# Rows by half, image and group, and row transfers of 32 and 64 rows, in a Fourier layer on one core

### Which function is being tuned?

```python
def reference(x, w1, w2):                       # x: (16, 128, 128, 32)
    return x + conv(gn(x), w1, w2)

def gn(v, eps=1e-05):                           # 32 groups of one channel: per image and channel
    m = jnp.mean(v, axis=(1, 2)); s = jnp.var(v, axis=(1, 2))
    return (v - m) / jnp.sqrt(s + eps)

def conv(x, w1, w2):
    xc = jnp.transpose(x, (0, 3, 1, 2))
    scale = sqrt(H * W)
    ft = jnp.fft.rfft2(xc, axes=(-2, -1)) / scale
    w1c = w1[..., 0] + 1j * w1[..., 1]
    w2c = w2[..., 0] + 1j * w2[..., 1]
    ft[:, :, :32, :32]  = einsum('bctq,dctq->bdtq', ft[:, :, :32, :32], w1c)
    ft[:, :, -32:, :32] = einsum('bctq,dctq->bdtq', ft[:, :, -32:, :32], w2c)
    out = jnp.fft.irfft(ft, n=W, axis=-1) * scale      # along W only
    return jnp.transpose(out, (0, 2, 3, 1))
```

### Which lines change?

In a step's 128 partitions the order was half, group (the four rows), image; now it is half, image, group. The transposes of `to_modes` put the products in that order, with a permutation matrix of 128 columns more in the table of constants. `low_rows` is now laid out by half, row, image, without padding. An image's low rows go out in two transfers of 32 rows, where there were eight of 8; a step's rows come in two transfers of 64 rows, where there was one of 128, and go out in two of 64, where there were eight of 16.

```diff
@@ -47,7 +47,6 @@
 NU = M2 // KQ
 BDN = 4
 DGE_RING = 1024
-PAD = 1024
 NXC = 4
 BDW = G4 * B
 WN = 2 * M2 * RI * C
@@ -88,11 +87,14 @@
         minus_eye[p, p % C] = -1.0
     cos_both = np.concatenate([cos_rhs, cos_rhs], 1)
     sin_both = np.concatenate([sin_rhs, -sin_rhs], 1)
-    both = np.concatenate([along_h, hilbert, cos_both, sin_both, back2, np.eye(P), minus_eye], 1)
+    by_image = np.zeros((P, P))
+    for s, g, b in np.ndindex(2, G4, B):
+        by_image[s * LOW + g * B + b, s * LOW + b * G4 + g] = 1.0
+    both = np.concatenate([along_h, hilbert, cos_both, sin_both, back2, np.eye(P), minus_eye, by_image], 1)
     return np.ascontiguousarray(both.astype(np.float32))
 
 
-NCONST = H + W + 2 * MODE + 2 * MODE + 2 * W + P + C
+NCONST = H + W + 2 * MODE + 2 * MODE + 2 * W + P + C + P
 
 
 def build(nc, x, w, tables, out):
@@ -104,16 +106,15 @@
         def sem(name):
             return ctx.enter_context(nc.semaphore(name))
 
-        STEP = P * PIX + PAD
-        low_rows = nc.dram_tensor("low_rows", [NI, STEP], F32, kind="Internal").ap()
+        low_rows = nc.dram_tensor("low_rows", [2, M1, B, PIX], F32, kind="Internal").ap()
 
 
         const = sb("const", NCONST)
         cut, at = [], 0
-        for n in (H, W, 2 * MODE, 2 * MODE, 2 * W, P, C):
+        for n in (H, W, 2 * MODE, 2 * MODE, 2 * W, P, C, P):
             cut.append(const[:, at:at + n])
             at += n
-        along_h, hilbert, cos_both, sin_both, back2, eye, minus_eye = cut
+        along_h, hilbert, cos_both, sin_both, back2, eye, minus_eye, by_image = cut
 
         spec = sb("spec", NI * ROW2)
         work = sb("work", WORK)
@@ -244,10 +245,7 @@
                     if i == 0:
                         sp.dma_start(image(out, b)[lo:hi], X[b % XS][lo:hi]).then_inc(x_out[b % XS][i], 16)
                     else:
-                        for g in range(G4):
-                            row = ((i - 1) * G4 + g) * B + b
-                            sp.dma_start(low_rows[:, row * PIX:(row + 1) * PIX],
-                                         X[b % XS][lo + g * NI:lo + (g + 1) * NI]).then_inc(x_out[b % XS][i], 16)
+                        sp.dma_start(low_rows[i - 1, :, b], X[b % XS][lo:hi]).then_inc(x_out[b % XS][i], 16)
 
             def reload(b):
                 k = b % XS
@@ -255,23 +253,22 @@
                 sp.dma_start(X[k], image(x, b)).then_inc(x_in[k], XIN)
 
             def stored(b):
-                for i, piece in enumerate(x_out[b % XS]):
-                    sp.wait_ge(piece, (16, 16 * G4, 16 * G4)[i] * (b // XS + 1))
+                for piece in x_out[b % XS]:
+                    sp.wait_ge(piece, 16 * (b // XS + 1))
 
             def load_weights(n):
                 sp.dma_start(work[:, RAW_AT[n % 4]:RAW_AT[n % 4] + WN], w[n]).then_inc(w_in[n % 4], 16)
 
             def load_rows(n):
-                src = low_rows[n, 0:P * PIX].rearrange("(p x) -> p x", p=P)
-                sp.dma_start(L[n % LS], src).then_inc(l_in[n % LS], 16)
+                for s in range(2):
+                    src = low_rows[s].rearrange("(g n) b x -> n b g x", n=NI)[n]
+                    sp.dma_start(L[n % LS][s * LOW:(s + 1) * LOW], src).then_inc(l_in[n % LS], 16)
 
             def store_rows(n):
                 sp.wait_ge(cor_added, NG * (n + 1))
                 for s in range(2):
-                    for g in range(G4):
-                        part = slice(s * LOW + g * B, s * LOW + (g + 1) * B)
-                        dst = out[:, s * (H - M1) + NI * g + n].rearrange("b w c -> b (w c)")
-                        sp.dma_start(dst, L[n % LS][part]).then_inc(l_out[n % LS], 16)
+                    dst = out.rearrange("b (j g n) w c -> j n b g (w c)", g=G4, n=NI)[3 * s, n]
+                    sp.dma_start(dst, L[n % LS][s * LOW:(s + 1) * LOW]).then_inc(l_out[n % LS], 16)
 
             for b in range(XS):
                 load(b)
@@ -295,10 +292,10 @@
                 if n >= 1:
                     store_rows(n - 1)
                 if n >= 2 and n + 1 < NI:
-                    sp.wait_ge(l_out[(n - 2) % LS], 16 * 2 * G4 * ((n - 2) // LS + 1))
+                    sp.wait_ge(l_out[(n - 2) % LS], 16 * 2 * ((n - 2) // LS + 1))
                     load_rows(n + 1)
             for s in range(LS):
-                sp.wait_ge(l_out[s], 16 * 2 * G4 * len(range(s, NI, LS)))
+                sp.wait_ge(l_out[s], 16 * 2 * len(range(s, NI, LS)))
 
         @block.gpsimd
         def _(pool):
@@ -522,7 +519,7 @@
             def correct(n, m):
                 half, unit = m % 2, m // 2
                 if m == 0:
-                    dve.wait_ge(l_in[n % LS], 16 * (n // LS + 1))
+                    dve.wait_ge(l_in[n % LS], 16 * 2 * (n // LS + 1))
                 dve.wait_ge(cor_done, NG * n + m + 1)
                 rows = Lcw[n % LS][:, unit * 2 * CG + half:(unit + 1) * 2 * CG:2, :]
                 nc.vector.tensor_tensor(rows, bank[6 - unit % 2 * 2 + half][:, :].rearrange("p (c w) -> p c w", w=W), rows,
@@ -642,7 +639,7 @@
                     for d in range(4):
                         dp = 4 * j + d
                         last = nc.tensor.transpose(bank[4 + j % 2][:, d * P:(d + 1) * P], MB[:, dp * P:(dp + 1) * P],
-                                                   eye)
+                                                   by_image)
                     last.then_inc(y_done, 1)
 
             def to_rows(n, unit):
```

### Where does the old version spend its time?

How to read it: one execution, slowest core, us unless ns; L and a number is a source line. 1 busy time by engine, 2 the same in 40 slices (tenths; PEclk the granted TensorE clock), 3 DMA queues, 4 the chain that set the end, 5 groups by cost and what they waited for, 6 DMA issues and landing times.

```text
span 529.1 us, 12883 instructions
## 1 busy us (share of the span) xinstructions
PE 446.8 (84%) x4992; PEld 391.5 (74%) x4992; DVE 374.5 (71%) x673; ACT 377.7 (71%) x994; POOL 301.2 (57%) x313
## 2 busy tenths in 40 slices
PE   0789999999999999999999999957858889888750
PEld 0678888878888888878888888756757778777740
DVE  3647696696696796786886963627367899887880
ACT  1789888878888788787798788493837788776200
POOL 3266967967868769669669668980413553240000
PEclk9999999999999999999999999986969999998975
DMA  8910474765765756756647747646599899999967
GB/s 351 435 46 0 133 261 100 271 224 130 264 213 161 260 175 197 256 147 226 256 100 272 262 102 273 252 112 244 182 429 370 276 278 347 287 257 263 262 146 159
DMA packets 10188, 118.75 MB, mean 224 GB/s; under 512 B 2832, under 2 KB 2832, under 8 KB 2960
## 3 DMA queue, kind: packets, MB, share of 16 engines
q1 hardware_dynamic: 10128, 117.93, 68.0%
HBM read 67.58 MB, written 50.33 MB: 223 GB/s over the span
## 4 chain that ended last, share of the span: by engine, by line
PE 51%; DVE 21%; ACT 14%; issue 5%; DMA 4%; SPq 2%; POOL 1%; DVEq 0%; ACTq 0%
DVE work L454 10%; PE bank L570 9%; PE bank L583 8%; ACT work L405 7%; PE bank L556 5%; PE bank L655 5%; PE bank L630 5%; PE bank L601 5%; PE bank L602 4%; PE bank L632 4%; PE bank L644 3%; ACT bd L387 3%; DVE work L528 3%; SPq L249 2%; DMA ubuf<-low_rows 2%
## 5 line engine op out<-in xcount | busy, mean ns | idle before, releaser
L454 DVE TENSOR_TENSOR work<-bank,work 128x512 f32<-128x512 f32 x128 | 140.7, 1169 | 49.1 <-PE bank L556 48.9
L405 ACT ACTIVATE work<-bank,mb 128x128 f32<-128x128 f32 x512 | 158.2, 491 | 19.8 <-PE bank L570 17.9
L570 PEld LDWEIGHTS bank<-const,bd 128*128 128x128 f32 x1024 | 127.5, 194 | 17.8 <-issue 15.9
L570 PE MATMUL bank<-const,bd 128*128 128x128 f32 x1024 | 134.8, 278 | 2.8 <-ACT work L405 2.8
L441 ACT ACTIVATE bd<-spec 32x256 f32<-32x256 f32 x256 | 106.2, 415 | 42.7 <-PE bank L632 39.2
L364 POOL TENSOR_TENSOR ubuf<-work,mb 128x512 f32<-128x512 f32 x64 | 82.4, 1288 | 44.0 <-issue 40.8
L317 POOL TENSOR_SCALAR bd<-work 128x512 f32<-128x512 f32 x64 | 74.8, 1169 | 32.7 <-PE bank L570 27.1
L460 DVE BATCH_NORM_STATS2 mb<-work 128x6 f32<-128x256 f32 x256 | 87.3, 435 | 8.4 <-DMA work<-x_in_dram 8.4
L556 PE MATMUL bank<-const,ubuf 128*128 128x128 f32 x512 | 80.3, 290 | 14.6 <-DVE work L454 12.2
L556 PEld LDWEIGHTS bank<-const,ubuf 128*128 128x128 f32 x512 | 66.2, 196 | 26.6 <-issue 26.5
L365 POOL TENSOR_TENSOR ubuf<-work,mb 128x512 f32<-128x512 f32 x64 | 82.5, 1289 | 0.0
(11 more groups left out here) (47 smaller groups left out, 512.1 us busy)
## 6 DMA issues: line engine op xcount, KB each, us to landing
work<-x_in_dram SPq DMA_DIRECT2D x16, 2048.0 KB
out_dram<-work SPq DMA_DIRECT2D x16, 1024.0 KB, 5.4
low_rows<-work SPq DMA_DIRECT2D x128, 128.0 KB
work<-w_dram SPq DMA_DIRECT2D x8, 2048.0 KB, 8.3
work<-low_rows SPq DMA_DIRECT2D x5, 2048.0 KB, 13.3
out_dram<-work SPq DMA_DIRECT2D x40, 256.0 KB, 5.0
ubuf<-low_rows SPq DMA_DIRECT2D x3, 2048.0 KB, 11.5
out_dram<-ubuf SPq DMA_DIRECT2D x24, 256.0 KB, 6.1
```

Source lines behind the costliest of these rows:

```text
L405: last = nc.scalar.activation(F[:, 1:FW, ch], a_bank[g % 2][:, c * H:(c + 1) * H], ACT.Copy, scale=rstd[:, par * C + ch:par * C + ch + 1])
L454: nc.vector.tensor_tensor(rows, t_bank[m % 2][:, :].rearrange("p (c w) -> p c w", w=W), rows, ALU.add).then_inc(added, 1)
L570: last = nc.tensor.matmul(a_bank[g % 2][:, c * H:(c + 1) * H], XC[g % NXC][:, c, :], along_h, start=True, stop=True)
```

### What were the times without the change?

| | before |
|---|---|
| median of 3 runs | 537.16 us (533.92 to 537.33) |
| profiled execution, its own time | 530.87 us |
| profiled execution, span | 529.1 us |
| PE busy | 446.8 us (84%) |
| DVE busy | 374.5 us (71%) |
| ACT busy | 377.7 us (71%) |
| POOL busy | 301.2 us (57%) |
| DMA | 118.75 MB, mean 224 GB/s |

### Faster or slower?

Change in run time: +4.2%.

The kernel became slower: 556.69 us (552.79 to 559.13) against 535.54 us (530.84 to 537.33; the three runs of the table before and the profiled one), a ratio of 1.042 with a 95% interval of 1.037 to 1.048. The profiled execution took 552.79 us, its span is 551.0 us. The bytes moved are the same, so the first look goes to the page: busy times, the slices and the transfers.

A forecast was written before the change was run, and what follows sets the result against it. TensorE was taken to bound the first phase, TensorE and VectorE the second once the first rows arrive. 537.2 us less 6 where the phases meet and 4 at the end gave 527 us, 8 times in 10 between 520 and 535.

The forecast's parts named there:

- Fewer issues end the first phase sooner.: Where the phases meet: two 32-row transfers replace one 64-row and eight 8-row ones, done near 371 us, 7 us earlier.
- That gain reaches the end, because VectorE waits 7.0 us for the rows.: Start of the second phase: VectorE waits 7.0 us for the first low rows, so the end moves by about 6 us.
- The row stores in between are off the path, since no later row load is waited for on VectorE.: Second phase, before the last store: row stores hold up nothing, so the sum has no term for them.
- The last store gains 4 us.: End of kernel: two 1 MB transfers, about 1 us issue, land in 8 to 10 us, against 13.4 us.
- The strongest way to the other side, slow DRAM addresses, 545 us.: Second phase: unpadded rows 256 KB apart slow each transfer, row loads come late, about 545 us; slower by over 1%: 0.10.
- The permutation costs nothing in the transposes.: Transposes: permutation matrix replaces same-size identity, same cost; larger table costs a few tenths of a microsecond at the start.

### Why was the prediction wrong?

The prediction was 527 us, from 6 us gained where the phases meet and 4 us at the end, and the kernel took 556.7 against 535.5 us. The main cause is that the change makes the row transfers of the second phase into transfers of 64 rows to or from one half of the partitions, and that with these TensorE stands still in the midst of its work: at the places where a loaded block of its own instructions ends, it stopped for 27.0 us in sum, against 5.4 us before. Two parts of the change do this, and each was shown by itself. Loading a step's rows in two halves, done alone in the kernel before, took 556.6 us (ratio 1.036). Merging a step's row stores from eight transfers to two, as the one difference between two kernels whose loads take all 128 partitions in one transfer, took the ratio to the kernel before from 0.988 to 1.011. With halves and eight stores it was 1.024, with halves and merged stores 1.042: the two losses nearly add up. With both undone, the low rows laid out by image in DRAM and the rest of the change kept, the kernel took 525.8 us, faster than before.

Point by point; the first correction is VectorE's first addition to the low rows, by which they must have arrived:

- **Fewer issues end the first phase sooner.** Right. Issue of the last image's low rows went from 10.97 to 1.51 us and the row loads began 6.0 us earlier (372.09 for 378.07 us). 7 us had been forecast, with a landing after 5.4 us; the 32-row stores took 6.3 us.
- **That gain reaches the end, because VectorE waits 7.0 us for the rows.** Wrong here. The step took for granted that a row load stays as fast as it was. The first rows took 8.8 us from the load's issue to the first correction before (378.07 to 386.9) and 13.2 us after (372.09 to 385.3), so 1.6 us were left. With loads over all 128 partitions (and eight row stores a step) the first correction came at 379.1 us, and the gain was there.
- **"The row stores in between are off the path, since no later row load is waited for on VectorE."** This step failed too, and the time between the first correction and the last, for which the sum had no term, grew by 25.7 us. No wait names these transfers, and in the kernel after none does: TensorE is late, with "issue" as the cause, which means that it waits for nothing that the profile shows. It stops at places 126 or 127 matmuls apart or a multiple of that, where a 16 KB block of its instructions ends, and goes on 1.4 us after the next block's packet has come. The sums of these stops, 5.4 us before and 27.0 us after, were 20.8 us with whole loads and merged stores, 19.7 us with loads in halves and the old stores, and 6.5 us with neither. Loading in halves made the larger part of the loss, 3.6 points of the ratio, and the later row loads, which the sentence takes to be off the path as well, share in it: with the loads in halves as the only change the time from the first correction to the last was 146.6 us, against 127.6 before.
- **The last store gains 4 us.** The sum's own terms, 1 us of issue and 8 to 10 us until both transfers have landed against 13.4 us, give 2.4 to 4.4 us; 2.2 us were measured. From the last store's issue to the end it takes 11.2 us (539.78 to 551.0). The estimate used the 1 MB image store, which lands 5.4 us after issue; but that one goes out of partitions 32 to 95, over both halves, and took 0.61 us for a row of 16 KB in the kernel before; a 64-row store out of one half takes 1.2 us for one. Nor do the 2.2 us need fewer issues: with eight transfers in the new order of rows, to the same addresses, the last store took 11.3 us (508.2 to 519.5), no longer than two merged ones. Eight transfers of 16 neighbouring partitions had taken 13.4 us; four partitions apart they did not.
- **The strongest way to the other side, slow DRAM addresses, 545 us.** The outcome lay on that side, for another reason. With the low rows at other, padded addresses and the same halves the kernel took 557.6 us, no less than the 556.7 us.
- **The permutation costs nothing in the transposes.** Nothing speaks against it: with the permutation in place, whole loads and eight row stores a step, the kernel ran in 525.8 us.

That the kernel without the two harmful parts comes near 527 us is partly luck: where the phases meet it gains 7.8 us instead of 6, and behind the last correction 2.1 us instead of 4, though its last store is still eight transfers.

That one half runs at half rate is seen in the rates: 387 to 400 us moved 431 GB/s before, 222 GB/s after and 207 GB/s with the loads in halves as the only change, the DMA engines being full each time. The Trainium skill, "SBUF — State Buffer", section "Door 1: The DMA port swizzle", says that partitions 0 to 63 reach 8 of 16 ports of SBUF, with an asymptote near 218 GB/s; the traces agree, with 207 to 222 GB/s. Its section "Can I just issue two DMAs to hit both halves?" says that only one transfer over all 128 partitions hits all 16 ports. A run differs, and it decides: two transfers over even and odd partitions moved 426 GB/s, and the kernel with them took 533.9 us, as before.

What stays open is how the merged stores delay the instructions. A row packet of a store takes 1.2 us both before and after, so it is no matter of rate. With eight stores of 16 rows, in the kernel of 525.8 us, the issues of one step took 5.0 to 9.1 us, and only then was the next row load issued; with merged stores 128 rows come within 1.2 us, and the load right behind them. Either of the two longest stops of the kernel after, 4.3 and 4.6 us, ends 12 to 14 us after such a pair was issued (from 460.37 and from 502.43 us on). The Trainium skill, "DMA: Bandwidth & Descriptors", section "Queues, rings and completion order", says that a DMA engine goes from one queue to the next only at the end of a packet of several descriptors. A four-row share of one engine would then go ahead of an instruction block. No run here tells that from a queue that is merely longer. Nor did any run change the instruction loads alone: that TensorE waits for them is argued from where its stops lie and when they end. And the lower granted clock behind a long stop (0.50 from 474.1 to 477 us) adds to the loss, by an amount that no run separates; TensorE's busy time grew by 7.5 us in all.

### What carries over to other kernels?

Before cutting or merging transfers, ask which partitions each one touches: 64 neighbouring partitions of one half moved at 207 to 222 GB/s, 128 partitions, or 64 alternate ones, at 400 to 431. Where TensorE's "issue" time lies at even distances in matmuls, as here at 126 or 127, look whether its instructions come late. The merged row stores, which no engine's wait names, cost 2.3 points of the ratio here, so a transfer is not off the path because no wait names it. And an issue that looks slow may be a pace that does good: eight small stores issued over 5 to 9 us, in place of two large ones issued in 1.2 us, made up those 2.3 points.

### What did the runs show of the hardware that was not expected?

- The profile counts 40 packets of 16 KB of instructions among those of the DMA engines; TensorE's stops lie 126 or 127 matmuls with their weight loads apart, or a multiple of that, which is such a packet by its size. It stood still there for 27 us of a 551 us span, and each of the two longest stops ended 1.4 us after a packet.
- Right behind a stop of 4.3 us the granted clock was 0.50, the 1.2 GHz level, from 474.1 to 477 us.
- A 16 KB row took 0.61 us on its DMA engine in loads over all partitions and 1.24 us in loads into one half, while the DMA engines counted as full in both.
- Eight stores of 16 rows took 13.4 us from issue to the end of the span when the 16 partitions were neighbours and 11.3 us when they lay four apart, to the same addresses.
- Cutting a load in two costs nothing as such: by halves it took the kernel from 535.4 to 556.6 us, by alternate partitions to 533.9 us (its own base: 533.7).
